# Level 1 of a block-wise triangular inverse computed from VectorE row products, with levels 5 and 6 written by ScalarE and the engines' work in a new order

**Profiler page.** The page is one execution under the profiler, slowest core; times in us unless marked ns, Lnnn a source line. Parts: engine busy times, 40 slices in busy tenths (PEclk is TensorE's granted clock), DMA queues, the critical chain, the costliest instruction groups (busy, mean ns, idle before and its releaser), DMA issues.

```text
span 424.8 us, 19435 instructions; the slowest of 8 cores (408.4 to 424.8 us)
## 1 busy us (share of the span) xinstructions
PE 358.3 (84%) x8504; PEld 260.5 (61%) x8504; DVE 266.5 (63%) x662; ACT 193.2 (45%) x366; POOL 254.6 (60%) x233
## 2 busy tenths in 40 slices
PE   0865969998898888898989789979997988889886
PEld 0521446666575676566657666766665775668874
DVE  3235495468766856777677854894679645553373
ACT  1365465346654554365536553456436332132221
POOL 3006738974678557867786786638884779482000
PEclk9985986899899969998999986989999569965799
DMA  7202010000082004000300050001000110002000
GB/s 202 95 0 101 5 64 6 2 4 4 5 245 84 4 3 130 2 3 6 128 2 4 5 128 1 5 4 64 5 3 5 29 40 3 29 5 100 0 2 12
DMA packets 5411, 16.31 MB, mean 38 GB/s; under 512 B 848, under 2 KB 1744, under 8 KB 4944
## 3 DMA queue, kind: packets, MB, share of 16 engines
q1 hardware_dynamic: 4464, 14.48, 11.2%
q10 hardware_dynamic: 864, 0.60, 0.6%
HBM read 14.94 MB, written 0.13 MB: 35 GB/s over the span
## 4 chain that ended last, share of the span: by engine, by line
PE 56%; DVE 17%; POOL 11%; issue 9%; ACT 5%; DMA 1%; DVEq 0%; ACTq 0%; POOLq 0%
PE ps L489 14%; PE ps L558 4%; PE ps L573 4%; POOL kq L371 4%; DVE k L1272 3%; PE ps L519 3%; DVE v L1272 3%; POOL k L375 3%; PE ps L635 3%; PE ps L667 2%; PE ps L649 2%; POOL kq L351 2%; PE ps L675 2%; PE ps L619 2%; DVE q L1272 2%
## 5 line engine op out<-in xcount | busy, mean ns | idle before, releaser
L371 POOL TENSOR_TENSOR kq<-kq,level_matrices 128x640 f32<-128x640 f32 x48 | 68.0, 1417 | 75.0 <-PE ps L519 68.1
L375 POOL TENSOR_TENSOR k<-k,level_matrices 128x512 f32<-128x512 f32 x48 | 58.3, 1215 | 0.0
L1272 DVE SCALAR_TENSOR_TENSOR k<-level_matrices,wa,k 128x511 f32<-128x511 f32 (+2 forms) x48 | 38.3, 843 | 10.6 <-ACT level_matrices L962 9.2
L489 PE MATMUL ps<-xnT,wa 128*128 128x131 f32 (+1 forms) x128 | 43.9, 482 | 0.2 <-ACTq L964 0.2
L1272 DVE SCALAR_TENSOR_TENSOR v<-level_matrices,wb,v 128x511 f32<-128x511 f32 (+2 forms) x48 | 38.9, 865 | 0.0
L558 PE MATMUL ps<-t_q,level_matrices 32*32 32x16 f32 x2048 | 25.3, 184 | 14.6 <-DVE t_q L1365 12.3
L558 PEld LDWEIGHTS ps<-t_q,level_matrices 32*32 32x32 f32 x2048 | 22.2, 111 | 25.2 <-DVE r_q L1385 11.8
L573 PEld LDWEIGHTS ps<-r_q,level_matrices 32*32 32x32 f32 x2048 | 22.9, 113 | 22.0 <-issue 13.1
L1047 ACT ACTIVATE u<-ps 128x256 f32<-128x256 f32 x32 | 12.3, 384 | 47.4 <-PE ps L635 46.4
L351 POOL TENSOR_TENSOR kq<-k,a 128x1024 f32<-128x1024 f32 x8 | 18.9, 2368 | 23.6 <-ACT q L997 23.6
L573 PE MATMUL ps<-r_q,level_matrices 32*32 32x16 f32 x2048 | 26.7, 185 | 7.3 <-issue 4.9
(11 more groups left out here) (165 smaller groups left out, 853.4 us busy)
## 6 DMA issues: line engine op xcount, KB each, us to landing
wa<-in_rows_a SPq DMA_DIRECT2D x8, 652.0 KB, 6.5
wb<-in_rows_b SPq DMA_DIRECT2D x8, 392.0 KB, 3.6
wc<-in_o_w SPq DMA_DIRECT2D x8, 256.0 KB, 4.1
d<-in_w_gate SPq DMA_DIRECT2D x1, 1024.0 KB, 9.2
d<-in_w_up SPq DMA_DIRECT2D x1, 1024.0 KB, 11.2
level_matrices<-in_w_down SPq DMA_DIRECT2D x1, 1024.0 KB, 4.7
small<-in_small_w SPq DMA_DIRECT2D x1, 280.0 KB, 6.9
k_hat<-in_x SPq DMA_DIRECT2D x2, 128.0 KB, 3.3
```

Of the source, the lines that this page charges most:

```text
L371: pool.tensor_tensor(second, second, before[:, :, 0].unsqueeze(2).broadcast_to([P, n, run]), ALU.mult)\
L375: pool.tensor_tensor(first, first, keys_before.unsqueeze(3).broadcast_to([P, PAIR, SEQ >> l, run]), ALU.mult).then_inc(sem["scaled"], 1)
L489: last = pe.matmul(out, w[:, w_at:w_at + P], src[:, k, first:] if kts > 1 else src[:, :], start=(k == 0), stop=(k == kts - 1))
L1272: dve.scalar_tensor_tensor(y, x, taps[:, at:at + 1], y, ALU.mult, ALU.add)\
```

**Starting point.**

| what | value |
|---|---|
| median of 3 executions | 424.01 us (423.1 to 425.72) |
| the profiled execution | 426.61 us |
| span of its slowest core (core 0) | 424.8 us |
| spans of the other cores | 408.4 to 417.3 us |
| PE busy | 358.3 us (84%) |
| PEld busy (weight loads) | 260.5 us (61%) |
| DVE busy | 266.5 us (63%) |
| POOL busy | 254.6 us (60%) |
| ACT busy | 193.2 us (45%) |
| chain that ended last | PE 56%, DVE 17%, POOL 11%, issue 9%, ACT 5% |

**Reference program.**

```python
xn = layernorm(x)
q, k, v = (silu(short_conv(xn @ w, conv_w)) for each of the three)      # 16 heads of 128
gk   = -exp(A_log) * softplus(xn @ f_w1 @ f_w2 + dt_bias)               # decay, per channel
beta = sigmoid(xn @ b_w)
q, k = l2norm(q) * 128 ** -0.5, l2norm(k)

def step(S, inp):                                   # over 512 tokens
    S = S * exp(g_t)[..., None]
    err = v_t - einsum('bhk,bhkv->bhv', k_t, S)
    S = S + b_t[..., None, None] * (k_t[..., None] * err[..., None, :])
    return S, einsum('bhk,bhkv->bhv', q_t, S)

o = o * rsqrt(mean(o * o) + 1e-5) * o_norm_w * sigmoid(xn @ g_w1 @ g_w2 + g_b2)
out = x + o @ o_w + ffn(xn)      # ffn: Hadamard rotations around a gated unit
```

**Patch.** Level 1 gets the form that level 0 had. VectorE multiplies the two early rows of each block of four tokens with the two late rows, matmuls with ones sum them over the channels (`row_scores`, which now serves both levels), and `join_fours` forms the block of four from eight short VectorE operations on rows, two of them predicated copies. The 32-wide tiles of level 1 and its copies, mask, transpose and update are gone. `join_pairs` reads the scores in PSUM without a mask. The products that levels 5 and 6 put into `r_t` are copied by ScalarE with a scale of -1 (`quads_out`, `r_half_out`) where VectorE did it before (`update_quads`, `update_half`). Level 2 of GpSimd's scaling now waits for VectorE's row products where it waited for TensorE's scores. The order of work is new on all engines: a group's levels 3 and up move by one iteration relative to the first levels on GpSimd, its scan ends within its own iteration on TensorE, and in the first steps the k and q projections come before the rest of the low-rank and beta products.

```diff
@@ -361,9 +362,10 @@
                 before = tot_at(l - 1).rearrange("p (n two) -> p n two", two=2)
                 n, run = EXTC >> l, 1 << (l - 1)
                 if l == 1:
-                    pool.wait_ge(sem["pairs_ready"], g + 1)
                     pool.wait_ge(sem["k_sq"], g + 1)
                     pool.wait_ge(sem["qk_ready"], g + 1)
+                if l <= 2:
+                    pool.wait_ge(sem["row_parts_ready"], 2 * g + l)
                 else:
                     pool.wait_ge(sem["scores_ready"], SC_PER_PAIR * g + l)
                 pool.wait_ge(sem["scaled"], SCALES * g + scaled_count(l - 1))
@@ -404,44 +406,36 @@
                 first_scales(0)
                 scale(0, 1)
                 scale(0, 2)
-                scale(0, 3)
-                scale(0, 4)
-                scale(0, 5)
-                spread_queries(0)
-                root(0)
-                scale(0, 6)
-                root(1)
-                spread_blocks(0)
-                scale(0, 7)
-                first_scales(1)
-                scale(1, 1)
-                scale(1, 2)
-                scale(1, 3)
-                scale(1, 4)
-                scale(1, 5)
-                spread_queries(1)
-                scale(1, 6)
             def body(b, m, s, f):
-                if m is not None:
-                    spread_blocks(m)
-                    scale(m, 7)
-                if b is not None:
-                    first_scales(b)
-                if s is not None:
-                    output_root(s)
-                if b is not None:
-                    scale(b, 1)
-                    scale(b, 2)
-                    scale(b, 3)
-                    scale(b, 4)
-                    scale(b, 5)
-                    root(b)
-                    spread_queries(b)
-                    scale(b, 6)
+                if s is not None:
+                    scale(s, 3)
+                    scale(s, 4)
+                    scale(s, 5)
+                    root(s)
+                    spread_queries(s)
+                    scale(s, 6)
+                    spread_blocks(s)
+                    scale(s, 7)
+                if m is not None:
+                    first_scales(m)
+                    scale(m, 1)
+                if f is not None:
+                    output_root(f)
+                if m is not None:
+                    scale(m, 2)
             def last_steps():
+                scale(7, 3)
+                scale(7, 4)
+                scale(7, 5)
+                spread_queries(7)
+                root(7)
+                scale(7, 6)
+                spread_blocks(7)
+                scale(7, 7)
+                output_root(6)
                 output_root(LAST)
             first_steps()
...
@@ -490,13 +487,14 @@
                                      start=(k == 0), stop=(k == kts - 1))
                 return last
-            def pair_scores(g):
-                pe.wait_ge(sem["pairs_ready"], g + 1)
+            def row_scores(g, l):
+                pe.wait_ge(sem["row_parts_ready"], 2 * g + l + 1)
                 wait(pe, sem["sc_free"], SC_PER_PAIR * g)
+                cols = QH << l
                 for n in range(NQ):
-                    last = pe.matmul(sc[0][quad(n), 0:(BLK + PAIR) * QH], sb["ones"][:, :],
-                                     pairs[:, :].rearrange("p (c n i) -> p c n i", n=NQ, i=QH)[:, :, n, :],
+                    last = pe.matmul(sc[l][quad(n), 0:(BLK + PAIR) * cols], sb["ones"][:, :],
+                                     row_parts[l][:, :].rearrange("p (c n i) -> p c n i", n=NQ, i=cols)[:, :, n, :],
                                      start=True, stop=True)
                 last.then_inc(sem["scores_ready"], 1)
...
@@ -778,123 +786,117 @@
             def first_steps():
+                low_rank(0)
+                project_k(0, 0)
+                beta_logits()
+                project_q(0)
+                project_k(0, 1)
                 project_g(0, 0)
+                low_rank(1)
                 project_g(0, 1)
-                project_k(0, 0)
-                project_k(0, 1)
-                project_q(0)
                 project_g(1, 0)
                 sums_of_products(0)
                 project_k(1, 0)
-                pair_scores(0)
-                scores(0, 1)
+                row_scores(0, 0)
                 project_g(1, 1)
+                row_scores(0, 1)
+                spread_c(0)
                 project_v(0, 0)
-                spread_c(0)
                 scores(0, 2)
+                project_k(1, 1)
+                project_v(0, 1)
+                x_product(0, 2)
...
+            def quads_out(g):
+                act.wait_ge(sem["r_prod"], product(g, SMALL))
+                act.wait_ge(sem["r_spread"], g + 1)
+                for n in (0, 2):
+                    last = act.activation(by_chunk(r_t[g % 2][:, :])[quad(n), :, quad(n + 1)],
+                                          ru_small[quad(n), 0:BLK * Q].rearrange("p (c i) -> p c i", c=BLK),
+                                          ACT.Copy, scale=-1.0)
+                last.then_inc(sem["quads_placed"], 1)
+            def r_half_out(g):
+                for e in range(PAIR):
+                    act.wait_ge(sem["r_prod"], product(g, LEVELS - 1, e))
+                    act.activation(by_chunk(r_t[g % 2][:, :])[0:HALF, e * NCH:(e + 1) * NCH, HALF:],
+                                   ru_p[e][0:HALF].rearrange("p (c i) -> p c i", i=HALF), ACT.Copy, scale=-1.0)\
+                       .then_inc(sem["halves_placed"], 1)
...
-            def pair_products(g):
+            def row_products(g, l):
                 k_heads, kq_heads = by_head(k_s[g % 2][:, :]), by_head(kq[g % 2][:, :])
-                dve.wait_ge(sem["scaled"], SCALES * g + 2)
-                wait(dve, sem["scores_ready"], SC_PER_PAIR * (g - 1) + 1)
-                for at, first, source, n in ((0, 0, 0, SEQ), (BLK * HALF, OWN, SEQ, P)):
-                    last = dve.tensor_tensor(
-                        pairs[:, at:at + PAIR * n // 2].rearrange("p (e i) -> p e i", e=PAIR),
-                        k_heads[:, :, first:first + n].rearrange("p e (i two) -> p e i two", two=2)[:, :, :, 0],
-                        kq_heads[:, :, source:source + n].rearrange("p e (i two) -> p e i two", two=2)[:, :, :, 1],
-                        ALU.mult)
-                last.then_inc(sem["pairs_ready"], 1)
+                dve.wait_ge(sem["scaled"], SCALES * g + scaled_count(l) - 1)
+                wait(dve, sem["scores_ready"], SC_PER_PAIR * (g - 1) + l + 1)
+                if l == 0:
+                    for at, first, source, n in ((0, 0, 0, SEQ), (BLK * HALF, OWN, SEQ, P)):
+                        last = dve.tensor_tensor(
+                            row_parts[0][:, at:at + PAIR * n // 2].rearrange("p (e i) -> p e i", e=PAIR),
+                            k_heads[:, :, first:first + n].rearrange("p e (i two) -> p e i two", two=2)[:, :, :, 0],
+                            kq_heads[:, :, source:source + n].rearrange("p e (i two) -> p e i two", two=2)[:, :, :, 1],
+                            ALU.mult)
+                else:
+                    for e in range(PAIR):
+                        for at, first, source, n in ((e * SEQ, 0, 0, SEQ), (BLK * P + e * P, OWN, SEQ, P)):
+                            last = dve.tensor_tensor(
+                                row_parts[1][:, at:at + n].rearrange("p (n s t) -> p n s t", s=2, t=2),
+                                k_heads[:, e, first:first + n].rearrange("p (n i) -> p n i", i=4)[:, :, 0:2]
+                                .unsqueeze(3).broadcast_to([P, n // 4, 2, 2]),
+                                kq_heads[:, e, source:source + n].rearrange("p (n i) -> p n i", i=4)[:, :, 2:4]
+                                .unsqueeze(2).broadcast_to([P, n // 4, 2, 2]), ALU.mult)
+                last.then_inc(sem["row_parts_ready"], 1)
...
             def join_pairs(g):
-                a_c, both = (x_q[0][:, BLK * QH * n:BLK * QH * (n + 1)].rearrange("p (c n) -> p c n", c=BLK)
-                             for n in range(2))
-                odd = [block_halves(ap, 0, 1)[:, :, :, 0] for ap in (at_q[0], c_row, r_q[:, :])]
-                dve.wait_ge(sem["at_ready"], (LEVELS - 1) * g + 1)
-                dve.tensor_tensor(a_c, odd[0], coef[:, :].unsqueeze(2).broadcast_to([P, BLK, QH]), ALU.mult)\
+                dve.wait_ge(sem["scores_ready"], SC_PER_PAIR * g + 1)
+                dve.wait_ge(sem["aq_ready"], (LEVELS + 1) * g + 1)
+                dve.copy_predicated(block_halves(aq_q[:, :], 0, 1),
+                                    masks[0].rearrange("p (n s) -> p n s", s=1).unsqueeze(1)
+                                    .broadcast_to([P, PAIR, QH, 1]).bitcast(U32),
+                                    packed(sc[0][:, BLK * QH:(BLK + PAIR) * QH], 0)).then_inc(sem["aq_ready"], 1)
+                keys = sc[0][:, 0:BLK * QH]
+                r_pairs, c_pairs = in_twos(r_q[:, :]), in_twos(c_row)
```

(114 more changed lines are left out.)

385 lines of the change are left out of this document (191 added, 194 removed).

**After the run.** New time over old: 1.041, so slower.

The changed kernel takes 441.9 us (median of 4 runs, 439.75 to 443.8). In the same measurement the kernel before takes 424.87 us. The ratio is 1.041, with a 95% interval of 1.031 to 1.051, so it is slower by 4%. The profile is of an execution of 443.8 us, and its slowest core, core 2, spans 441.9 us. The median of the eight cores' spans is 430.8 us, where it was 413.3 us. Some executions show a lower granted clock and take longer: ratios and intervals leave them out, a time given alone is the median of all, and the profile of the last experiment is of one of them. Core 2 had a granted clock of 0.65 between 108 and 156 us, where the median core had 0.86, so stages are read outside that stretch, or on core 7.

A forecast was written before the change was run, and what follows sets the result against it. It took TensorE as the nearest thing to a bound, busy 42.77 of 48 us in the steady stretch. It summed 424 - 15 (TensorE) + 4 (VectorE) - 2 (start) = 411 us, range 399 to 425.

The forecast's parts named there:

- TensorE gets back 1.9 us a group by the tiles, 15 us in all: On TensorE: dropping a level of 32-wide tiles, less a new sum, plus less transpose wait, saves 1.9 us a group, 15 us.
- the 1.3 us of the sum that were work: On TensorE, per group: 2.2 us of tile instructions gone, less about 0.9 us for the added sum with ones.
- the sum: The whole forecast: 424 us, less 15 for TensorE, plus 4 for VectorE, less 2 for the start, is 411 us.
- the other 0.6 us: On TensorE, per group: a third of its wait for the transposes, 5.3 us over three groups, goes.
- VectorE ends 2.4 us a group busier and takes back 0.5 us of them: On VectorE: 2.4 us a group busier, slack kept; with 17% of the chain it costs 0.5 us a group, 4 us.
- what was priced: On VectorE: level 1's two products of 512 elements, 0.68 us each.
- 3.5 us were set: On VectorE, per group: seven short row steps, the dearest kin at 1.10 us, take perhaps 3.5 us.
- The way to end slower: Ten VectorE row steps near 1.1 us each, GpSimd's level 2 waiting behind: 441 us; slower by over 1% had chance 0.16.
- The start gives 2 us: In the first steps, putting the projections ahead should save 2 us.

The follow-up runs named there:

- the last experiment: Level 0's row products put behind the normalization and the start of r on VectorE, against the kernel with the root early: 433.29 us, ratio 1.015.

**Why the prediction was wrong.**

The main cause of the slowdown is a place in GpSimd's new order. GpSimd's root of the output norm, one operation of 0.70 us, comes behind level 1's scaling. VectorE, which needs the root before it may start r and form level 1's row products, stands still for 5.3 us in a group, 32.4 us in all, where it waited 1.7 us in all before. With that one operation moved ahead of the scaling and nothing else changed, the kernel took 433.8 us; the ratio to the kernel before fell from 1.041 to 1.011. How much of the loss lies there depends on the measure: three quarters by these ratios of the slowest core, two thirds by the median core over several executions (433.7 us changed, 421.3 us with the root early, 415.6 us before), and about half by the period of a group in one profiled execution of each (45.9, 44.7 and 43.6 us).

Point by point:

- **TensorE gets back 1.9 us a group by the tiles, 15 us in all.** This is the step that failed. The work did shrink: TensorE's busy time, counted as if all of it ran at 2.4 GHz, fell by an estimated 2.1 us a group, from 36.5 to 34.4 us. That is more than the 1.3 us of the sum that were work; the other 0.6 us were a share of TensorE's wait for VectorE's transposes, which did go as well. But neither became time, since other waits grew. TensorE's wait for the state alone went from 3.0 us in all to 11 us, its idle time rose by 1.8 us a group in total, and half the clock cost 2.6 us more, as 10.7 us of its busy time in a group ran at 1.2 GHz where 5.5 us had. These 4.4 us stand against the 2.1 us of work and make each group 2.3 us longer.
- **VectorE ends 2.4 us a group busier and takes back 0.5 us of them.** The large products cost what was priced, 0.69 us each, and the seven row steps of the join less, about 2.3 us where 3.5 us were set. But VectorE's busy time fell, from 31.6 to 30.2 us a group; the convolutions of keys and values alone took 1.1 us a group less (38.3 and 38.9 us in all before, 34.5 and 33.9 us after). And the row steps are not what costs: with the last six of them left out (so that r lacks level 1), VectorE was busy 2.0 us less in a group and the kernel took 441.5 us. What VectorE takes back comes from its waits.
- **The way to end slower.** It named dear row steps, with GpSimd's level 2 waiting behind them in order, at 441 us. That the time came out there is luck, as it was met by another mechanism. GpSimd's level 2 does wait, 4.0 us in a group, and not because the steps are dear: VectorE stands ahead of them waiting for GpSimd itself. With the root early that wait was still 2.9 us.
- **The start gives 2 us.** It gave next to none: the sums of squares of the first group came 0.8 us later in the span than before, those of the second 0.2 us earlier.
- **What was left out.** The diff gave GpSimd and VectorE new orders, and the sum had no term for the waits that these make in the loop. The new place of the root was in the diff, and the trace of before showed VectorE's normalization, which needs the root, in line ahead of the row products.

The copies of levels 5 and 6 that moved to ScalarE are cleared as a cause: with them back on VectorE the kernel took 444.6 us.

What stays open is the last 1.0 us a group, 8 us, between the kernel with the root early and the kernel before. By the median core over several executions it is 6 us, and by the slowest core the two are not told apart (ratio 1.011, interval 0.999 to 1.023). In TensorE's time for one group (with the root early idle 5.23 us, busy 39.37, of it 9.77 at half clock, work 34.51) the 1.0 us is 0.9 us more idle time and 2.2 us more from half clock, less 2.0 us of work. Three changes on top of the early root did not bring it back. Moving level 2's update of r and the next state ahead of the query convolutions only moved the wait, and took 448.0 us. Filling TensorE's wait for the state with matmuls that nothing reads raised the clock and took 436.4 us. Keeping the normalization and the start of r away from GpSimd's level 1 took 433.3 us. That the new order of TensorE's scan and levels is to blame is what these leave over, and it is argued, not shown: an order that hides those waits wasn't tried. Neither was one that shortens VectorE's wait for ScalarE's squares of the output, which grew from 9.9 to 27.1 us in all on one core and was 27.3 us with the root early. When the copies of levels 5 and 6 filled part of it, it fell to 10.0 us and no time came back, but those copies are work themselves.

**What to carry to other kernels.**

Work that is taken off a busy engine is time only if the waits around it don't grow: look for the loop that passes through all engines, and count for each in-order queue what an operation stands behind, above all a short one that another engine waits for. Here a root of 0.70 us behind 4.6 us of scaling made VectorE wait 32.4 us in all, and the old place of that one operation gave back 9 to 12 us of the median core's time. Removing a wait of 5.3 us gave back 1.25 us a group: the work behind it then ran beside another engine's and took 4.0 us longer, and moving two of its operations out of that engine's way gave no more time. So follow each fix to the next thing that ends last, before it is counted in full.

**What the runs showed of the hardware.**

Two VectorE operations with both inputs in SBUF became three to four times longer in the mean (from 0.42 to 1.68 and to 1.39 us), and up to five times, when GpSimd's scaling ran beside them. The normalization of 128x256 elements rose from 0.42 to 2.09 us next to a GpSimd multiplication of 1.82 us that began 0.01 us earlier, and it went back to 0.42 us when that multiplication was moved away. The Trainium skill, in "SBUF — State Buffer", section "Who interferes with whom", says that a VectorE instruction with two SBUF inputs contends with a GpSimd instruction that reads SBUF. The trace agrees: 2.09 us is close to the 1.82 us of the one and the 0.42 us of the other in a row, 2.24 us.

Between two of the kernels TensorE's granted clock changed with where its idle time lay and not with the amount. With the root early, three matmuls a group that nobody reads, put into its wait for the state, lowered the time at half clock from 109 to 88 us of a core, though TensorE's idle time was 5.2 us a group without them and 5.3 us with them. The kernel was still no faster: 436.4 us where it took 433.8 us, with intervals that meet (1.017 to 1.041 and 0.999 to 1.023).
